# A decoder layer on one core: the last stage with own buffers, all loads issued at once, and the expert rows summed on TensorE

**Profiler page.** One profiled execution on the slowest core, in us unless ns is written; L12 is line 12 of the kernel. 1 busy time (PEld: TensorE's weight loads), 2 busy tenths in 40 slices (PEclk: granted clock), 3 DMA queues, 4 the chain that ended last, 5 costly groups with the idle time before them and its releaser, 6 DMA issues. The chain is left out here.

```text
span 1570.4 us, 26205 instructions
## 1 busy us (share of the span) xinstructions
PE 1163.9 (74%) x6328; PEld 922.0 (59%) x6329; DVE 1205.3 (77%) x3185; ACT 686.8 (44%) x1776; POOL 707.0 (45%) x708
## 2 busy tenths in 40 slices
PE   5699999999999422046663599999999999997000
PEld 4588888888888300045552276776767767675000
DVE  4798898888976399857785388887888878885586
ACT  2386676676765300025541244444444444443233
POOL 4555554654653000006777234334333343344696
PEclk9799999999998755566665799999999999999555
DMA  3304224134043239067754221212212112110695
GB/s 91 104 5 148 67 79 147 53 94 147 22 149 99 66 98 382 4 210 235 268 182 131 69 64 59 65 61 67 67 57 67 61 64 69 57 61 25 252 358 199
DMA packets 130369, 176.79 MB, mean 113 GB/s; under 512 B 11660, under 2 KB 109712, under 8 KB 128016
## 3 DMA queue, kind: packets, MB, share of 16 engines
q1 hardware_dynamic: 117648, 142.53, 28.5%
q0 software_dynamic: 12672, 33.71, 5.7%
HBM read 114.05 MB, written 63.19 MB: 113 GB/s over the span
## 5 line engine op out<-in xcount | busy, mean ns | idle before, releaser
L1595 PE MATMUL bank<-arena 128*128 x1088 | 240.7, 379 | 0.6 <-ACT arena L1626 0.5
L1573 PE MATMUL bank<-arena 128*128 x544 | 240.2, 594 | 0.1
L1528 POOL DMA_INDIRECT pair_out_scratch<-arena x136 | 142.9, 1051 | 198.6 <-ACT arena L1633 164.5
L1595 PEld LDWEIGHTS bank<-arena 128*128 128x128 f32 x1088 | 204.1, 190 | 27.4 <-issue 1.1
L1670 DVE TENSOR_TENSOR arena<-bank,arena 128x512 f32<-128x512 f32 x136 | 94.0, 691 | 121.5 <-PE bank L1573 121.5
L1573 PEld LDWEIGHTS bank<-arena 128*128 128x128 f32 x544 | 103.6, 191 | 116.8 <-issue 115.1
L1226 POOL DMA_INDIRECT slots_scratch<-arena x128 | 123.9, 968 | 79.9 <-issue 73.5
L1626 ACT ACTIVATE arena<-bank 128x512 f32<-128x512 f32 x136 | 70.2, 602 | 169.7 <-PE bank L1585 169.7
L1643 ACT ACTIVATE arena<-arena 128x512 f32<-128x512 f32 x136 | 85.8, 631 | 131.7 <-DVE arena L1691 128.5
L504 PE MATMUL bank<-arena 128*128 128x256 f32 x512 | 117.2, 388 | 5.0 <-DVE arena L392 5.0
L504 PEld LDWEIGHTS bank<-arena 128*128 128x128 f32 x512 | 99.1, 195 | 19.0 <-issue 5.3
(11 more groups left out here) (266 smaller groups left out, 2751.2 us busy)
## 6 DMA issues: line engine op xcount, KB each, us to landing
arena<-slots_scratch SPq DMA_DIRECT2D x136, 129.0 KB, 2.2
arena<-x_dram SPq DMA_DIRECT2D x34, 512.0 KB, 4.5
arena<-ctx_rows_dram SPq DMA_DIRECT2D x32, 512.0 KB, 6.3
arena<-pair_out_scratch SPq DMA_DIRECT2D x32, 512.0 KB, 7.3
x_scratch<-arena SPq DMA_DIRECT2D x14, 1024.0 KB, 7.1
arena<-x_scratch SPq DMA_DIRECT2D x28, 512.0 KB, 8.3
arena<-ctx_cols_dram SPq DMA_DIRECT2D x16, 512.0 KB, 9.2
arena<-w_dram SPq DMA_DIRECT2D x16, 512.0 KB, 10.4
```

What stands on the lines that cost most here:

```text
L1528: pool.indirect_dma_start(out=pair_out[:, :], out_offset=bass.IndirectOffsetOnAxis(ap=dest_now[j][:, u:u + 1], axis=0), in_=y[j][:, u, :], ...
L1573: ins = pe.matmul(ps[u][:, :], xs_t[:, u, c, :], pick(w1_sb, e[u])[:, :, c, :].rearrange("p e n -> p (e n)"), start=(c == 0), stop=(c == K ...
L1595: ins = pe.matmul(ps[4 + u][:, 0:D], h_t[:, u, c, :], pick(w2_sb, e[u])[:, :, c, :].rearrange("p e n -> p (e n)"), start=(c == 0), stop=(c ...
```

**Old kernel.**

| What (kernel before) | Value |
|---|---|
| Median time, three runs | 1574.13 us |
| Profiled execution: time, span | 1572.18 us, 1570.4 us |
| Last load or scatter of the stage ahead is issued | 1447.33 us (scatter, L1528) |
| First loads of the last stage issued (scale row, bias row, then rows) | 1453.05, 1453.44, 1453.92 us |
| VectorE's first addition of rows (L1809) | starts 1464.02 us |
| GpSimd's inverse deviation (L376), groups 2 to 8, starts | 1479.04, 1490.68, 1502.85, 1514.49, 1526.79, 1538.45, 1550.14 us |
| L376 on GpSimd, 8 in the stage | 17.3 us, 2167 ns each |
| L1809 on VectorE, 8 in the stage | 18.3 us, 2291 ns each |
| ScalarE L1792 (8 sequences of a group) | 4.04 us a group |
| Last VectorE instruction (L1823) | starts 1563.18 us, 2.29 us |
| DMA from 1440 to 1571 us | 32.02 MB |
| TensorE in the last stage | no work, granted clock 0.50 |

**Computes.**

```python
y = jnp.einsum('teh,ehd->ted', h, w2) + b2
out = jnp.einsum('ted,te->td', y, combine)
out = _ln(out + xf, ln_g, ln_b)          # per token: (v - mean) / sqrt(var + 1e-5) * g + b
...
x = x + _L0_ffn_ref(_layernorm(x, axis=-1), ...)
```

**Modification.** The last stage is written anew. Every group has its own `ya` and `yb` tiles, and the residuals of six groups have their own tiles beside the two that are held. SyncE issues all loads in order, in halves of a group, without waiting for a buffer, and then the stores in halves of a group. TensorE multiplies the identity with `ya` and `yb` and sums both in PSUM, four banks to a group; VectorE takes its statistics, and ScalarE its input, from PSUM. ScalarE computes the deviation with Sqrt, and VectorE takes the reciprocal and the shift. GpSimd keeps only the bias addition, which from the third group on starts when VectorE has finished the group ahead. VectorE multiplies and adds in halves of a group, and waits for the scale row only ahead of its first multiplication. The loops over groups are unrolled. The final wait for the scatters of the stage ahead moves from GpSimd to SyncE. (The removed lines of the last stage are cut here; they stand in the listing above.)

```diff
--- before.py
+++ after.py
@@ -1517,6 +1517,9 @@
                             apart(sp)
                         sp.dma_start(xs[j][:, u, :], slots[bass.ds(addr[u] * P, P), :]).then_inc(xs_in[j][u], 16)
                 units(sp, unit)
+                for j in range(2):
+                    for u in range(U):
+                        sp.wait_ge(y_out[j][u], 16 * (NU // 2 + (NU % 2 and j == 0)))
 
             @block.gpsimd
             def _(pool):
@@ -1548,9 +1551,6 @@
                         scatter(m - 1, 1 - j, None)
                 units(pool, unit)
                 scatter(NU - 1, (NU - 1) % 2, None)
-                for j in range(2):
-                    for u in range(U):
-                        pool.wait_ge(y_out[j][u], 16 * (NU // 2 + (NU % 2 and j == 0)))
 
             @block.tensor
             def _(pe):
@@ -1700,128 +1700,129 @@
         carve = carver()
 
 
-        ya, yb, res_b, mix, z = ([carve(G, D) for _ in range(2)] for _ in range(5))
-        res = x2
+        held_x2 = x2
+        ya, yb = ([carve(G, D) for _ in range(NG)] for _ in range(2))
+        res = held_x2 + [carve(G, D) for _ in range(NG - 2)]
+        z = ya
         norms = [(carve(G, 6), carve(G, 2), carve(G)) for _ in range(2)]
-        product, shift = ([carve(G) for _ in range(2)] for _ in range(2))
+        deviation, shift = ([carve(G) for _ in range(2)] for _ in range(2))
         g_sb = carve(D)
         b_sb = carve(D)
-        ln_in = sem("ln_in")
-        ya_in, yb_in = ([sem(f"{n}_in{j}") for j in range(2)] for n in ("ya", "yb"))
...
+        assert carve.at() <= below_held
+        HALVES = (slice(0, G // 2), slice(G // 2, G))
+        group = [NG - 2, NG - 1] + list(range(NG - 2))
+        gain_in, bias_in = sem("gain_in"), sem("bias_in")
+        rows_in = [[sem(f"rows_in{f}_{h}") for h in range(2)] for f in range(NG)]
+        res_in = [sem(f"res_in{f}") for f in range(NG)]
+        mix_psum = sem("mix_psum")
+        stats_d, moments_d, deviation_d, rstd_d = (
+            sem("stats_d"), sem("moments_d"), sem("deviation_d"), sem("rstd_d"))
+        shift_done, z_normed, z_scaled = sem("shift_done"), sem("z_normed"), sem("z_scaled")
+        res_ready, out_ready, out_stored = sem("res_ready"), sem("out_ready"), sem("out_stored")
         y_rows = pair_out.rearrange("(k n p g) d -> k n p g d", k=2, p=P, g=G)
 
-        def turns(eng, turn):
-
...
+        def mix(f, i):
+
+            return ps[(f % 2) * BANKS + i][:, :]
 
         with nc.Block() as block:
             @block.sync
             def _(sp):
-                sp.dma_start(g_sb, ln_g.partition_broadcast(P)).then_inc(ln_in, 16)
-                sp.dma_start(b_sb, ln_b.partition_broadcast(P)).then_inc(ln_in, 16)
...
+                for f, g in enumerate(group):
+                    for h, half in enumerate(HALVES):
+                        for k, t in enumerate((ya[f], yb[f])):
+                            sp.dma_start(t[:, half].unsqueeze(1),
+                                         y_rows[k][bass.ds(g, 1), :, half].rearrange("n p g d -> p n g d"))\
+                              .then_inc(rows_in[f][h], 16)
+                    if f == 0:
+                        sp.dma_start(b_sb, ln_b.partition_broadcast(P)).then_inc(bias_in, 16)
+                        sp.dma_start(g_sb, ln_g.partition_broadcast(P)).then_inc(gain_in, 16)
+                    if f > 1:
+                        load_packed(sp, res[f], x2_dram, g, res_in[f])
+                for f, g in enumerate(group):
+                    for h, half in enumerate(HALVES):
+                        sp.wait_ge(out_ready, f * 2 + h + 1)
+                        sp.dma_start(out[g * G + h * G // 2:g * G + (h + 1) * G // 2].rearrange("g p d -> p g d"),
+                                     z[f][:, half]).then_inc(out_stored, 16)
+                sp.wait_ge(out_stored, 32 * NG)
 
             @block.gpsimd
             def _(pool):
-                pool.wait_ge(ln_in, 32)
-
...
+                pool.wait_ge(bias_in, 16)
+                for f in range(NG):
+                    if f > 1:
+                        pool.wait_ge(res_in[f], 32)
+                        pool.wait_ge(out_ready, f * 2)
+                    pool.tensor_tensor(res[f], res[f], b_sb.unsqueeze(1).to_broadcast([P, G, D]), ALU.add)\
+                        .then_inc(res_ready, 1)
+
+            @block.tensor
+            def _(pe):
+                for f in range(NG):
+                    if f > 1:
+                        pe.wait_ge(z_normed, (f - 1) * G)
+                    for i in range(BANKS):
+                        if i % 2 == 0:
+                            pe.wait_ge(rows_in[f][i // 2], 32)
+                        for t in (ya[f], yb[f]):
+                            ins = pe.matmul(mix(f, i), ident[:, :], t[:, 2 * i:2 * i + 2, :].rearrange("p g d -> p (g d)"),
+                                            start=(t is ya[f]), stop=(t is yb[f]))
+                        ins.then_inc(mix_psum, 1)
 
             @block.scalar
             def _(act):
-                def normed(g, j, u):
-                    act.wait_ge(shift_done, g + 1)
-                    act.wait_ge(out_stored[j], u * 16 + FREE)
+                for f in range(NG):
+                    j = f % 2
+                    act.wait_ge(moments_d, f * G + G)
+                    act.activation(deviation[j], norms[j][1][:, :, 1], ACT.Sqrt, bias=eps_col[:, 0:1])\
+                       .then_inc(deviation_d, 1)
+                    act.wait_ge(shift_done, f + 1)
                     for b in range(G):
-                        act.activation(z[j][:, b, :], mix[j][:, b, :], ACT.Identity, bias=shift[j][:, b:b + 1],
-                                       scale=norms[j][2][:, b:b + 1]).then_inc(z_normed, 1)
-
-                with act.Fori(0, NG // 2) as n:
-                    for j in range(2):
-                        normed(n * 2 + j, j, n)
+                        act.activation(z[f][:, b, :], mix(f, b // 2)[:, (b % 2) * D:(b % 2 + 1) * D], ACT.Identity,
+                                       bias=shift[j][:, b:b + 1], scale=norms[j][2][:, b:b + 1]).then_inc(z_normed, 1)
 
             @block.vector
             def _(dve):
-                dve.wait_ge(ln_in, 32)
-
...
+                def scaled(f, h):
+
+                    part = z[f][:, HALVES[h]]
+                    if f == 0 and h == 0:
+                        dve.wait_ge(gain_in, 16)
+                    dve.wait_ge(z_normed, f * G + (h + 1) * G // 2)
+                    dve.tensor_tensor(part, part, g_sb.unsqueeze(1).to_broadcast([P, G // 2, D]), ALU.mult)\
+                       .then_inc(z_scaled, 1)
+
+                def added(f, h):
+
+                    part = z[f][:, HALVES[h]]
+                    dve.wait_ge(z_scaled, f * 2 + h + 1)
+                    dve.wait_ge(res_ready, f + 1)
+                    dve.tensor_tensor(part, part, res[f][:, HALVES[h]], ALU.add).then_inc(out_ready, 1)
+
+                for f in range(NG + 1):
+                    j = f % 2
+                    stats, moments, rstd = norms[j]
+                    if f < NG:
+                        for b in range(G):
+                            dve.wait_ge(mix_psum, f * BANKS + (b // 2 + 1))
+                            dve.bn_stats(stats[:, b, :], mix(f, b // 2)[:, (b % 2) * D:(b % 2 + 1) * D])\
+                               .then_inc(stats_d, 1)
                         for b in range(G):
                             dve.wait_ge(stats_d, f * G + (b + 1))
                             apart(dve)
                             dve.bn_aggr(moments[:, b, :], stats[:, b, :]).then_inc(moments_d, 1)
-                    if k is not None:
-                        dve.wait_ge(z_normed, k * G + (G + FREE))
...
+                    if f > 0:
+                        scaled(f - 1, 0)
+                    if f < NG:
+                        dve.wait_ge(deviation_d, f + 1)
+                        dve.reciprocal(rstd, deviation[j]).then_inc(rstd_d, 1)
+                        dve.wait_ge(rstd_d, f + 1)
+                        dve.scalar_tensor_tensor(shift[j], moments[:, :, 0], -1.0, rstd, ALU.mult, ALU.mult)\
+                           .then_inc(shift_done, 1)
+                    if f > 0:
+                        added(f - 1, 0)
+                        scaled(f - 1, 1)
+                        added(f - 1, 1)
 
 
 # ---- launch: one core; inputs laid out, outputs as the reference has them ----
```

More of the change, by code:

```diff
@@ L1717, in decoder_layer @@
-        res_ready, out_ready = sem("res_ready"), sem("out_ready", FREE)
-        y_rows = pair_out.rearrange("(k n p g) d -> k n p g d", k=2, p=P, g=G)
-        def turns(eng, turn):
[L1722 to L1727, removed]
+        assert carve.at() <= below_held
@@ L1771, in turn @@
[L1771 to L1783, removed]
@@ L1784, in _ @@
-                turns(pool, turn)
+                pool.wait_ge(bias_in, 16)
[17 more added lines that the diff above has]
+                        ins.then_inc(mix_psum, 1)
```

(20 more changed lines are left out.)

**Estimate beforehand.** The prediction took GpSimd to bound the old last stage and VectorE the new: 1484 us after two turns, six of 9.9 us to 1543, then 5 and 4, making 1552. It forecast 1556 us, range 1548 to 1566.

**After the run.** Run time went down by 1.5%.

The changed kernel took 1550.36 us (median of four runs, 1548.71 to 1550.91 us) against 1573.27 us for the kernel before (four runs, 1571.03 to 1577.30 us): a ratio of 0.985, with a 95% interval of 0.9828 to 0.9872. That is 22.9 us less.

A forecast was written before the change was run, and what follows sets the result against it.

The forecast's parts named there:

- The stage is bound by GpSimd, and taking the deviation from it frees the groups: Last stage before: GpSimd spends 4.5 us on bias addition and 3.4 on power per 11.8 us group; VectorE waits through ScalarE.
- VectorE then sets the pace: Last stage after the change: VectorE's own work, 9.2 us a group before contention, sets the distance between groups.
- 9.9 us a group, of which 0.7 for contention: VectorE's turn: 9.2 us of work plus 0.7 because GpSimd's 4.5 us addition outlasts 3.3 us of statistics; six turns give 1543.
- The last multiplications and additions, 5 us: End of the last stage: VectorE's closing multiplications and residual additions after the six turns take 5 us.
- the prediction's sum: Second turn ends at 1484, six turns of 9.9 us reach 1543, last operations 5, store 4: 1552 us against a 1570.4 span.
- The first two groups are TensorE's, VectorE through its second turn at 1484 us: Start of last stage: TensorE starts cold; sums ready at about 1469 and 1476 us, VectorE's second turn done at 1484.
- the store: End of the last stage: the final half-size store takes 4 us.
- Transfers do not bind: Last stage loads and stores: about 32 MB, up to 89 us from 1455, over by 1544, each group's rows ahead of need.
- The strongest way to the other side: TensorE's clock stays at half: 14 us a group, sums end at 1572, kernel about 1588 us; any slower outcome given 0.04.
- Placement: GpSimd's 4.5 us bias addition stands beside VectorE's 3.3 us of statistics; its overrun was given 0.7 us a group.

**Why the prediction was right, and which step of it was wrong.**

The prediction said 1556 us in a range of 1548 to 1566; the kernel took 1550.36 us, down from 1573.27. Direction and size were right. One premise, the one it began with, was wrong, and the sum came as close as it did because errors in its terms cancelled.

**"The stage is bound by GpSimd, and taking the deviation from it frees the groups": wrong.** GpSimd was busy 11.41 of 12 us between 1514 and 1526 us, and its steps stood in the chain. But with the deviation and the shift put back on GpSimd alone the kernel took 1552.27 us, 1.9 us more than the changed kernel (2.8 us by the traces, from the last scatter to the end). With sum and deviation both put back it took 1560.21 us, and with the sum alone put back, the bias addition kept beside the statistics, 1560.78: no price for the deviation. The rows had shown waits as work: the epsilon addition's 2.17 us and the power's 3.42 us before the change are 0.25 and 1.67 us when VectorE is idle or at its statistics. The rest was waiting for VectorE's operations with two inputs in on-chip memory, which exclude GpSimd's instructions for their whole length. One group in the timeline of the kernel before:

```profile
1498.16 4.04 ACT L1792 ACTIVATE arena<-arena 128x256 f32<-128x256 f32 x8 [7.97 <-POOL arena L1783]
1502.23 2.68 DVE L1819 TENSOR_TENSOR arena<-arena 128x2048 f32<-128x2048 f32 x1 [1.37 <-ACT arena L1792]
1502.85 2.16 POOL L376 TENSOR_SCALAR arena<-arena 128x8 f32<-128x8 f32 x1
1504.95 2.29 DVE L1823 TENSOR_TENSOR arena<-arena 128x2048 f32<-128x2048 f32 x1
1505.09 3.67 POOL L378 TENSOR_TENSOR arena<-arena,exponents 128x8 f32<-128x8 f32 x1
1507.16 2.29 DVE L1809 TENSOR_TENSOR arena<-arena 128x2048 f32<-128x2048 f32 x1
1508.84 0.66 POOL L1779 TENSOR_TENSOR arena<-arena 128x8 f32<-128x8 f32 x1
1509.66 0.25 POOL L1783 TENSOR_SCALAR arena<-arena 128x8 f32<-128x8 f32 x1 [0.16 <-POOL arena L1779]
1509.95 4.04 ACT L1792 ACTIVATE arena<-arena 128x256 f32<-128x256 f32 x8 [7.75 <-POOL arena L1783]
```

The epsilon addition (L376) ends 0.10 us after VectorE's multiplication (L1819), and the product (L1779) 0.05 us after its sum of rows (L1809). So the 11.8 us of a group were a loop: 4.1 us until ScalarE was through, 7.2 us of VectorE's multiplication, residual addition and sum, and only 0.5 us of GpSimd's product and shift behind them. VectorE's own instructions filled about 10.4 us of it, and it waited 1.3 to 1.4 us for ScalarE. With sum and deviation put back in the changed kernel VectorE has no such wait, but a collision of 1.4 us with the bias addition stands in its place, and so the distance is nearly the same (11.67 us). The kernel before with nothing but its deviation moved was not run. And with the deviation put back alone, GpSimd had no idle time either; its waits were shorter there because VectorE works in halves, and whole tiles were not tried.

**"VectorE then sets the pace": right, and the sum of rows taken off VectorE is the main cause of the outcome.** What counted was VectorE's own time in a group. The sum on TensorE takes 2.25 us out of each turn: with the sum back on VectorE, the bias addition kept beside the statistics, the turns were 11.84 us apart, with it on TensorE 9.59. From the last scatter to the end, that is 112.7 against 101.0 us, 11.7 of the 22.1 us, net of a late release at the end that only the changed kernel pays. The other 10.3 us came at the two ends of the stage, as the kernel with sum and deviation put back shows: an earlier start with the rows' loads first (4.2 us), and a tail in half tiles (about 5 us). The traces show these places; which edit gave each was not isolated.

**"9.9 us a group, of which 0.7 for contention": nearly right, by two errors.** A turn takes 8.15 us alone, not 9.2, since half-size starts, reciprocal, shift and waits added about 0.25 us and not 1.3, and the contention costs 1.43 us, not 0.7: GpSimd's 4.5 us addition starts with the 3.3 us of statistics and aggregation, and VectorE's multiplication waits for its end. Without the bias addition every turn was 8.16 us. The contended turns were also five, not six, since GpSimd's first two additions ran while VectorE waited for rows and sums. The six turns took 56.1 us against 59.4 predicted.

**"The last multiplications and additions, 5 us": too little.** They took 9.3 us, since the last group's bias addition is released only when the group ahead is done, and VectorE waited 4.45 us for it. The release was in the diff; the prediction's sum left out its last turn.

**"The first two groups are TensorE's, VectorE through its second turn at 1484 us": right in kind, 3.5 us too late.** TensorE started at the 1.2 GHz level at 1458.40 us and was at 2.4 GHz about 3.8 us later; the sums of the two groups were ready by 1467.4 and 1474.3 us, not 1469 and 1476, and the second turn ended at 1480.5 us.

These add up: 3.5 and 3.3 us less, 4.3 more, and 0.6 less in the store give the 1549.2 us of span against the 1552.4 of the prediction's sum. Two of the errors paid for a third, which is luck.

**"Transfers do not bind": right.** With each group's loads held back until the sums of the group two ahead were made, the kernel took 1549.28 us, the same. Issuing all loads at once brought nothing; each group kept its own buffers in that run, so what they are worth by themselves was not tried.

**The strongest way to the other side, a TensorE that stays at half clock: did not come.** The clock fell during one of the later groups, begun after 2.45 us without work, and its sums took 8.83 us, still less than VectorE's 9.59. The last group, begun after 2.46 us without work, kept 2.4 GHz and took 7.13 us.

**Placement** was worth more than the prediction gave it. With the sum on VectorE and the bias addition released by the end of the group ahead, the two collided: the sum's halves took 6.65 instead of 2.35 us, and the kernel took 1578.71 us, slower than before the change. Releasing the addition at the end of the sum instead gave 1560.78 us. The Trainium skill, in "SBUF — State Buffer", section "Who interferes with whom", says that a VectorE instruction with two inputs in SBUF, the on-chip memory of the tiles, contends with a GpSimd instruction that reads SBUF, and that their shared port pair is an exclusive lock; a VectorE instruction with at most one SBUF input, outside the 2-port modes, does not contend. The traces here agree: in the changed kernel the multiplication begun during GpSimd's addition ended 1.08 us after it, near the 1.2 us that it takes alone. With the sum on VectorE, the eight statistics with their input in SBUF took 2.70 us both beside that addition and without it.

**What to carry to other kernels.**

Where VectorE and GpSimd both work from on-chip memory, a GpSimd row's time is not its work: compare the same instruction beside statistics and beside two-input additions (the power: 1.67 and 3.67 us) before calling GpSimd the bound. Count as VectorE's time in a turn its own operations and what is left of GpSimd's instruction when VectorE comes to its next two-input operation, and release GpSimd's long instruction by the event after which VectorE does one-input work, looking at the last turn by itself. An idle TensorE that takes a pure addition off VectorE is worth it even at four matrix instructions for each 128 x 512 sum, as long as its time for a group stays below VectorE's: here 7.13 us, or 8.83 partly at the 1.2 GHz level, against 9.59.

**What the runs showed of the hardware.**

- A GpSimd instruction of 0.25 us (8 elements a partition) took 2.17 us beside VectorE's whole-tile operations of 2.3 to 2.5 us, and 1.09 us beside half tiles of 1.22 us: cutting VectorE's operations in half also cuts what GpSimd waits.
- Two engines that take turns need not lose time: with sum, deviation and shift back on VectorE and GpSimd, GpSimd's waits filled with VectorE's work, and the turns (11.67 us) were no longer than without GpSimd's deviation (11.84 us).
- TensorE summed 128 x 2048 pairs in float32 in 7.13 us at 2.4 GHz with VectorE and GpSimd at work and the DMA share at 1.02, against 7.03 and 7.13 us for as many matrix instructions in the expert stage at that clock: it was hardly slowed, if at all.
- From the last scatter's issue to the next stage's first load went 5.72 us before and 4.37 or 4.38 us in the changed kernel and its six variants. The final wait moved from GpSimd to SyncE, and seven initial semaphore increments on GpSimd left; which of the two gave the 1.3 us was not tried.
